# Three-layer GIN on one core: the dense streams' h and z stores move from SP's queue to ACT's, and ACT's z copy moves ahead of the next units

**Trace summary.** How to read it: one execution, slowest core, us unless ns; L and a number is a source line. 1 busy time by engine, 2 the same in 40 slices (tenths; PEclk the granted TensorE clock), 3 DMA queues, 4 the chain that set the end, 5 groups by cost and what they waited for, 6 DMA issues and landing times. The chain is left out here.

```text
span 6591.3 us, 76375 instructions
## 1 busy us (share of the span) xinstructions
PE 4498.5 (68%) x18682; PEld 2770.9 (42%) x18875; DVE 4287.8 (65%) x12063; ACT 3628.3 (55%) x6938; POOL 2922.2 (44%) x2810
## 2 busy tenths in 40 slices
PE   4357757886776776776777565868675777566776
PEld 4323323442322332332333454657553554455664
DVE  3268857885664333665333686969694777577887
ACT  0046645555765555776555695858464666353322
POOL 5677647774713332002333000057667664003776
PEclk9988989998998898999888787979787888667998
DMA  4267766886997887998999997767886666555664
GB/s 59 42 216 281 280 217 236 284 290 249 348 346 272 297 298 263 352 360 300 319 320 309 381 398 272 271 213 244 294 286 238 236 248 220 199 181 172 199 207 143
DMA packets 592824, 1703.87 MB, mean 259 GB/s; under 512 B 170172, under 2 KB 174033, under 8 KB 582788
## 3 DMA queue, kind: packets, MB, share of 16 engines
q1 hardware_dynamic: 502788, 1557.06, 66.8%
q0 software_dynamic: 89600, 141.92, 7.7%
HBM read 930.95 MB, written 770.40 MB: 258 GB/s over the span
## 5 line engine op out<-in xcount | busy, mean ns | idle before, releaser
L1447 POOL DMA_INDIRECT o_sums<-agg,src_e x600 | 618.9, 1032 | 1400.2 <-POOLq L122 746.4
L1968 POOL DMA_INDIRECT a_sums<-agg,src_e x400 | 434.6, 1087 | 895.8 <-POOLq L122 765.7
L762 PE MATMUL psum<-o_d_hid,w 128*128 128x512 f32 x496 | 314.1, 767 | 273.9 <-ACT o_d_zo L729 273.9
L1513 DVE TENSOR_TENSOR o_xs<-h_src,psum 128x512 f32<-128x512 f32 x150 | 97.0, 684 | 549.0 <-PE psum L1526 489.1
L743 DVE BATCH_NORM_STATS2 stat_all<-psum 128x6 f32<-128x512 f32 x392 | 261.1, 691 | 273.2 <-PE psum L762 272.6
L581 POOL DMA_INDIRECT z_sums<-agg,src_e x200 | 216.1, 1081 | 487.3 <-POOLq L122 415.5
L762 PEld LDWEIGHTS psum<-o_d_hid,w 128*128 128x128 f32 x496 | 102.2, 227 | 452.5 <-issue 448.1
L762 PE MATMUL psum<-i_d_hid,w 128*128 128x512 f32 x288 | 169.0, 717 | 174.6 <-ACT i_d_zo L729 174.6
L733 ACT ACTIVATE o_d_hid<-psum,cols 128x512 f32<-128x512 f32 x248 | 170.4, 687 | 205.1 <-PE psum L762 196.3
L1214 POOL DMA_INDIRECT dst_e<-table,gdst_i x200 | 217.8, 1089 | 131.4 <-issue 67.0
L2091 POOL DMA_INDIRECT q_got_rows<-x2d,dst_e x200 | 207.8, 1039 | 151.0 <-ACT q_xn L2187 66.8
(11 more groups left out here) (461 smaller groups left out, 14702.7 us busy)
## 6 DMA issues: line engine op xcount, KB each, us to landing
zd<-o_d_zo SPq DMA_DIRECT2D x194, 512.0 KB, 8.3
o_d_zin<-zd SPq DMA_DIRECT2D x124, 512.0 KB, 6.5
o_d_hin<-hd SPq DMA_DIRECT2D x124, 512.0 KB, 4.6
hd<-o_d_hin SPq DMA_DIRECT2D x124, 512.0 KB, 7.2
zd<-i_d_zo SPq DMA_DIRECT2D x100, 512.0 KB, 7.6
he<-i_ht SPq DMA_DIRECT2D x75, 512.0 KB, 6.1
agg<-i_rows SPq DMA_DIRECT2D x75, 512.0 KB
ze<-i_hid SPq DMA_DIRECT2D x75, 512.0 KB
```

The lines of the kernel that those rows point to most:

```text
L762: pe.matmul(self.p2[:, c, :], w2[:, l, :], self.hid[:, c, :], start=True, stop=True).then_inc(self.mm2, 1)
L1447: pool.indirect_dma_start(sums[:, g % 2, t, :], None, agg[0][:, :], bass.IndirectOffsetOnAxis(ap=src_e[:, c:c + 1], axis=0), bounds_check= ...
L1968: pool.indirect_dma_start(sums[:, g % 2, t, :], None, of[:, :], bass.IndirectOffsetOnAxis(ap=src_e[:, c:c + 1], axis=0), bounds_check=LAST ...
```

**Starting point.**

| | before |
|---|---|
| median of 3 runs | 6620.99 us (6617.37 to 6625.24) |
| the profiled execution's own time | 6593.16 us |
| its span | 6591.3 us |
| PE, DVE, ACT, POOL busy | 68%, 65%, 55%, 44% |
| q1, the queue of SP's transfers | 1557.06 MB, 66.8% of 16 engines' span |
| h store of `sources`, issue to landing | 7.2 us (median of x124) |
| h load, z load of `sources` | 4.6 us, 6.5 us |

**Task.**

```python
h = relu(layernorm(x))
for l in range(3):
    h_res = h
    msg = relu(h[src] + edge_attr @ We[l] + be[l])
    agg = segment_sum(msg, dst, num_segments=n)
    z = h + agg
    z = relu(z @ W1[l] + b1[l]) @ W2[l] + b2[l]
    z = (z - mean(z, 0)) * rsqrt(var(z, 0) + 1e-5) * gamma[l] + beta[l]
    h = relu(z) + 0.1 * h_res
x = x + h
```

**Modification.** All h and z stores of the dense streams, in the three layers, are issued by ACT at the start of its step instead of by SP at the end of SP's step. In layers two and three ACT's step also has a new order: it copies z of unit j-2 out of PSUM before, not after, it makes the unit j+2. The last z store follows ACT's last instruction of the stage. Loads, buffers, arithmetic and the waits of each instruction stay as they were; SP still waits for all stores at the end of a stage.

```diff
 class Nodes:                        # layers two and three
         def sp_step(self, sp, j):
             if j >= 0:
                 self.load_h(sp, j + 2)
                 self.load_z(sp, j + 3)
-            self.store_h(sp, j)
-            self.store_z(sp, j - 3)

         def sp_end(self, sp):
-            self.store_z(sp, self.n - 1)
...
+        def act_end(self, act):
+            self.store_z(act, self.n - 1)
+
         def act_step(self, act, j):
-            l, m = self.l, j + 2
-            for c in range(2 if self.has(m) else 0):
-                act.wait_ge(self.loaded_z[m % 3], 16 * (m // 3) + 16)
-                act.activation(self.zin[:, m % 3, c, :], self.zin[:, m % 3, c, :], ACT.Relu, bias=norm_c[:, l - 1:l],
-                               scale=norm_a[:, l - 1:l]).then_inc(self.unit_ready, 1)
+            self.store_h(act, j)
+            self.store_z(act, j - 3)
+            l = self.l
             m = j - 2
             for c in range(2 if self.has(m) else 0):
                 act.wait_ge(self.counted, 2 * m + c + 1)
                 reuse(act, self.stored_z[m % 2], 16 * (m // 2))
                 act.activation(self.zo[:, m % 2, c, :], self.p2[:, c, :], ACT.Copy).then_inc(self.z_ready, 1)
+            m = j + 2
+            for c in range(2 if self.has(m) else 0):
+                act.wait_ge(self.loaded_z[m % 3], 16 * (m // 3) + 16)
+                act.activation(self.zin[:, m % 3, c, :], self.zin[:, m % 3, c, :], ACT.Relu, bias=norm_c[:, l - 1:l],
+                               scale=norm_a[:, l - 1:l]).then_inc(self.unit_ready, 1)
             for c in range(2 if self.has(j) else 0):
                 act.wait_ge(self.mm1, 2 * j + c + 1)
...
 class FirstNodes:                   # layer one
         def sp_step(self, sp, j):
             self.load(sp, j + 2)
-            self.store_h(sp, j - 3)
-            self.store_z(sp, j - 5)

         def sp_end(self, sp):
-            self.store_z(sp, self.n - 1)
...
+        def act_end(self, act):
+            self.store_z(act, self.n - 1)
+
         def act_step(self, act, j):
+            self.store_h(act, j - 3)
+            self.store_z(act, j - 5)
             m = j - 4
...
 # begin, into and sources, at the end of ACT's program
                 z_out(GE - 1)
+                nodes.act_end(act)
```

**Outcome.** The edit saved 2.7% of the run time.

The kernel went from 6623.11 us to 6439.65 us (medians of 4 runs each, 6433.73 to 6443.24 after), ratio 0.9733, 95% interval 0.9716 to 0.975. The profiled executions have spans of 6591.3 us before and 6438.1 us after; what follows splits these 153.2 us (the profiled execution before, 6593.16 us, was shorter than each of the four runs, so they are less than the 183 us between the medians).

The account below looks back on a forecast made before the run. It took the transfers and one queue's issue order to pace layers two and three. About 56 us from the gathering stages and 33 from the two others, say 90, with layer one zero, gave 6530 us, range 6410 to 6630.

Parts of the forecast that it names:

- The change makes the kernel faster: Layers two and three: stores stuck behind SP's 714.7 us wait for h stores to land leave sooner; faster given 0.74.
- Stores leave about 2 us earlier: Layers two and three: stores leave when ACT enters the step, about 2 us before SP reached them.
- The loop stays and shortens: Gathering stages: loads still need landed h stores, z copies landed z stores; 62 steps of about 8.2 us get shorter.
- The size: Two gathering stages: filling the DMA share to 1.0 would give 113 us; half expected, about 56 us.
- The edge stages give a third of 100 us, 33 us: The two other stages of layers two and three: about 100 us of DMA room, a third expected, about 33 us.
- ACT's two issues per step: Gathering stages: two issues of 0.43 us a step cost ACT 107 us, inside its 453 us of idle time.
- Layer one stays: Layer one: bound by PE and DVE, so its gain was put at zero.
- The strongest way to the other side: Transfers already at their limit, queues only share it, ACT's issues and wait lengthen the chain: 6675 us; slower given 0.16.

**Why the prediction was right on the direction and the range, and too small by half.**

The main cause of the measured outcome: in the stages of layers two and three that gather sources, SP issued a store of h, then waited for that same store to land before the next load into its buffer, and the next finished h stood behind that wait in SP's program. A step was one landing (7.58 us) plus the issue of two loads behind it (about 0.9 us): 8.45 us. Moving the stores to ACT takes them out from behind the wait; the step fell to 6.95 us (in layer three from 8.52 to 7.28 us), the two stages from 558 and 559 us to 470 and 487 us. These 160 us are the whole gain of 153.2 us between the profiled executions and 7 us that the rest of the kernel gave back. The 62 steps of each stage account for them: 62 x 1.50 = 93 us and 62 x 1.24 = 77 us, near the 88 and 72 us measured. The proof is a run with everything left on SP in the old order and only a fourth buffer for h in those two stages: it took 6372.14 us against 6609.2 us, its two stages 432 and 450 us, since the landing for which SP then waited was that of a store issued one step earlier.

Point by point:

- *The change makes the kernel faster, since stores stand behind SP's wait for an h store to land.* Right. With the stores alone moved to ACT the kernel gained 108 us, with the z copy's new place alone 27 us, and none of the latter in the two gathering stages (557 and 559 us).
- *Stores leave about 2 us earlier.* Too small: a finished h waited 9.29 us for its store before and 4.61 us after in layer two's gathering stage, 4.7 us less.
- *The loop stays and shortens, paced by the 8.3 us landing of a z store as much as by h.* Right for h, wrong for z. An h buffer still goes round from load to store to load, in 20.8 us instead of 25.3, and SP still waits 608.6 us for h landings (714.7 before), but only loads stand behind that wait now. The step of 8.2 us came from windows of 510 and 530 us that are shorter than the stages (558 and 559 us); that it was near the z store's 8.3 us was chance. With only the h stores on ACT and the z stores back on SP, 133 of the 183 us remained, and with the z copy alone moved ahead ACT waited 332.1 us for z stores in the two stages instead of 111.8, while the step stayed at 8.45 us.
- *The size: 113 us to be had in the gathering stages, from filling a DMA share of 0.88 to 0.90 up to 1.0, of which half.* This is the step that failed. The room (114 us by its rows as printed) was taken from the share, and the half of it was a guess. The stages gained 160 us while their share went from 0.85 and 0.89 to just 0.90 and 0.93. A full share in layer two's stage stood for 281 / 0.85 = 331 GB/s before and 333 / 0.90 = 370 GB/s after, so the share did not show the room. The rate showed more of it: 281 and 303 GB/s there against 333 and 344 GB/s in the edge stages of the same kernel. The Trainium skill says the same on its page "Perfetto Trace Analysis", section "Identifying the Most-Contended Engine": for DMA, go by the memory rate and not by occupancy, which 16 engines make misleading. The trace agrees: plus 0.05 of share against plus 19% of rate in layer two.
- *What the rate says of the size.* Carrying the same bytes at 344 GB/s would have given 558 x 281 / 344 = 456 us and 559 x 303 / 344 = 492 us, 169 us less. That this is near the 160 us measured is luck: 344 GB/s was not the limit (378 GB/s passed in a run with the stores on SP ahead of the loads), and with half the bytes of each h store left out the changed kernel's two stages lost only 14 and 20 us. The gain came from the shorter step of the loop.
- *The edge stages give a third of 100 us, 33 us.* Wrong: 494 to 488 us and 477 to 478 us. Not for want of transfer rate, since with the stores on SP ahead of the loads, and the z copy ahead as well, these stages fell to 468 and 454 us at 351 and 362 GB/s. On ACT the h stores stand behind edge work in its program: a finished h waits 11.00 us for its store in layer two, against 4.80 us before. With the stores alone moved, these stages grew to 505 and 507 us; the earlier z copy brought them back.
- *ACT's two issues per step, 0.43 us each, fit into its idle time.* Borne out in the gathering stages: they got shorter with 0.33 and 0.47 us (medians 326 and 470 ns) for the two issues on ACT.
- *Layer one stays.* Nearly: it ended at 1564 us instead of 1556 us in the profiled executions. Three further runs that left layer one as it was ended it at 1559 to 1561 us, three further runs with its stores on ACT at 1559 to 1563 us, so no run shows that these 8 us are the change's.
- *The strongest way to the other side, transfers already at their limit that two queues only share.* It did not come about for the kernel, as the limit was not reached: 370 and 378 GB/s passed through the same stages from SP's queue with the stores ahead of the loads. Its second half, that ACT's place for the stores costs time, shows in the edge stages above (505 and 507 us with the stores alone moved). The outcome bears on the page "DMA: Bandwidth & Descriptors" of the Trainium skill, section "Issuing engines are not separate DMA queues", which says that transfers of all issuing engines run on the same 16 DMA engines, and that issuing from several saves only time on the sequencer. The trace agrees that a second queue is not needed for the rate (one queue 370 and 378 GB/s, two queues 333 and 348). What moving the stores saved was not the time to issue them (0.33 and 0.47 us on ACT, 0.43 us each on SP) but a wait of one landing per step ahead of them.

The forecast of 6530 us thus had the direction for the right reason and the size from the wrong account; 6439.65 us fell inside the range because the range was 220 us wide.

What stays open: what exactly paces the changed kernel. In its gathering stages a finished h still waits 4.61 us for ACT to issue its store, and ACT waits 142.1 us in all for z stores to land. With half of each h store left out the stages lost only 14 and 20 us, so a chain of waits holds them more than the rate does. That the chain goes through ACT is likely but not shown, and which link of it is the last was not tried.

**What to carry to other kernels.**

When one queue issues loads and stores in program order, look for a load that waits for a store's landing and ask what stands behind it: if the landing is that of the store issued just before, and the next store stands behind the wait, the loop takes one landing per step. Here the order helped most (stores ahead of the loads on the same queue, with the z copy ahead, 6301.86 us), then one more buffer (6372.14 us), so that the wait is for an older store. Moving the stores to a compute engine's queue (6439.65 us) helped least of the three, as ACT came to them 4.61 us after the data was ready in the gathering stage and 11.00 us after it in the edge stage of layer two. For the room that the transfers have, the GB/s of the kernel's other stretches told more than the DMA share, but only as a floor: the best of these stages had 344 GB/s before, and runs with another order or one more buffer reached 378 and 377. What a change gives back is read from the step of the loop that it shortens.

**What was not expected of the hardware.**

A share of the DMA engines of 0.94 went with 344, 370 and 351 GB/s in different stages and kernels, and one of 0.89 with 303, 324 and 326 GB/s, so the same share covered rates that differ by nearly 8%. One queue that mixes loads and stores reached 378 GB/s over a stage of 449 us, more than two queues with loads and stores apart reached in any of these stages (348 GB/s).
